# A two-layer cross-attention kernel on eight cores: output turned by two plain transposes per batch, and idle products in TensorE's waits

**Profiler page.** The page is one execution under the profiler, slowest core; times in us unless marked ns, Lnnn a source line. Parts: engine busy times, 40 slices in busy tenths (PEclk is TensorE's granted clock), DMA queues, the critical chain, the costliest instruction groups (busy, mean ns, idle before and its releaser), DMA issues. The chain is left out here.

```text
span 294.4 us, 6971 instructions; the slowest of 8 cores (289.9 to 294.4 us)
## 1 busy us (share of the span) xinstructions
PE 266.9 (91%) x2465; PEld 167.7 (57%) x2470; DVE 223.4 (76%) x467; ACT 192.2 (65%) x404; POOL 155.7 (53%) x213
## 2 busy tenths in 40 slices
PE   8689999989999999999998877668799899999995
PEld 8655555656667576665665674226673367644442
DVE  2558789878998989989898674999659415788663
ACT  6135887867788788787777549997222573556653
POOL 8139917218979797897781513555037001207771
PEclk9799999999999999999999999999799999999999
DMA  7747575736283836576420000000003000000000
GB/s 128 190 112 174 145 211 160 153 119 178 66 216 97 210 98 178 163 177 186 111 58 2 2 2 0 1 0 2 1 0 108 3 2 0 3 0 1 2 0 36
DMA packets 26004, 24.27 MB, mean 82 GB/s; under 512 B 4145, under 2 KB 23794, under 8 KB 25970
## 3 DMA queue, kind: packets, MB, share of 16 engines
q1 hardware_dynamic: 21072, 18.91, 24.6%
q0 software_dynamic: 1008, 3.34, 4.6%
q10 hardware_dynamic: 3890, 1.57, 2.3%
HBM read 16.33 MB, written 7.34 MB: 80 GB/s over the span
## 5 line engine op out<-in xcount | busy, mean ns | idle before, releaser
L902 DVE TENSOR_REDUCE M<-PS 128x8 bf16<-128x1024 f32 x72 | 87.3, 1217 | 7.3 <-PE PS L581 6.8
L777 ACT ACTIVATE PT<-PS 128x512 f32<-128x512 f32 x144 | 82.5, 600 | 13.7 <-PE PS L600 12.2
L600 PE MATMUL PS<-QDW,KPB 97*128 97x512 f16 x144 | 54.3, 386 | 3.3 <-DMA QDW<-MT 2.6
L627 PE MATMUL PS<-PT,VR 128*25 128x128 f32 x1152 | 38.9, 274 | 0.1
L1074 PE MATMUL PS<-onesf 128*128 128x128 f32 x254 | 37.4, 300 | 1.4 <-DVE onesf L1062 1.1
L1074 PEld LDWEIGHTS PS<-onesf 128*128 128x128 f32 x254 | 34.1, 211 | 3.6 <-issue 2.3
L627 PEld LDWEIGHTS PS<-PT,VR 128*25 128x25 f32 x1152 | 29.4, 104 | 2.4 <-issue 1.9
L581 PE MATMUL PS<-KD,HL 32*128 32x512 f16 x144 | 28.0, 385 | 1.8 <-ACT HL L753 0.8
L1524 POOL TENSOR_TENSOR HLE<-HE,HH 128x512 f16<-128x512 f32 x15 | 17.3, 1159 | 19.2 <-ACT HH L1640 19.0
L600 PEld LDWEIGHTS PS<-QDW,KPB 97*128 97x128 f16 x144 | 13.4, 97 | 22.4 <-issue 17.0
L438 POOL TENSOR_SCALAR NWT<-STATS 128x4 f32<-128x4 f32 x14 | 2.7, 195 | 43.0 <-DVE KD L881 24.3
(11 more groups left out here) (223 smaller groups left out, 573.3 us busy)
## 6 DMA issues: line engine op xcount, KB each, us to landing
k_scratch<-HL SPq DMA_DIRECT2D x27, 128.0 KB, 3.1
q_scratch<-HL SPq DMA_DIRECT2D x27, 128.0 KB, 3.8
KPB<-k_scratch SPq DMA_DIRECT2D x9, 384.0 KB
QDW<-q_scratch SPq DMA_DIRECT2D x36, 96.0 KB
CX<-in_ctxT SPq DMA_DIRECT2D x9, 256.0 KB, 4.8
X<-in_x SPq DMA_DIRECT2D x6, 256.0 KB, 4.7
w_raw<-in_w POOLq DMA_DIRECT2D x6, 256.0 KB, 5.6
w_raw<-in_w POOLq DMA_DIRECT2D x3, 320.0 KB, 4.5
```

The lines of the kernel that those rows point to most:

```text
L600: nc.tensor.matmul(bank[2 + g % 2], KP[u][0:MROW + 1, g, tok], QD[u][0:MROW + 1, g, :, tok], start=first, stop=True).then_inc(st_mm, 1)
L627: ins = nc.tensor.matmul(bank[4][32 * c:32 * c + VS, half * S:(half + 1) * S], values[:, start:start + VS], PT[:, b % 2, n // HG, n % HG * ...
L777: nc.scalar.activation(PT[:, b % 2, g, :], bank[2 + g % 2], ACT.Exp, scale=SCALE).then_inc(exped, 1)
L902: nc.vector.tensor_reduce(M[:, b % 2, 2 * HG * half:2 * HG * (half + 1)], PS[:, at:at + 1024].rearrange("p (h t) -> p h t", t=S), AX.X, AL ...
```

**Starting point.**

- median of 3 runs: 295.68 us (293.49, 295.68, 322.89)
- the profiled execution: 296.17 us, its slowest core's span 294.4 us
- spans of the eight cores: 289.9 to 294.4 us
- mean granted clock of the cores: 0.982 to 0.994
- TensorE (PE) busy: 266.9 us, 91%
- VectorE (DVE) busy: 223.4 us, 76%
- ScalarE (ACT) busy: 192.2 us, 65%
- GpSimd (POOL) busy: 155.7 us, 53%

**Reference program.**

```python
x = x + xattn0(layernorm(x), ctx, ctx)      # "layer 0"
x = x + ffn0(layernorm(x))                  # the dense stage
x = x + xattn1(layernorm(x), ctx, ctx)      # "layer 1", masked
x = x + moe1(layernorm(x))

def xattn(q, k, v):
    scores = einsum('bhqd,bhkd->bhqk', qh, kh) / sqrt(DK)
    out = einsum('bhqk,bhkd->bhqd', softmax(scores), vh)
    return out.transpose(0, 2, 1, 3).reshape(b, s, d) @ Wo.T + bo

def ffn0(x):                                # two maxima over ALL of the tensor
    xq = fake_quant(x, sigmoid(clip_x) * max(abs(x)) / 127)
    h = silu(xq @ Wg.T) * (xq @ Wu.T)
    return fake_quant(h, sigmoid(clip_down) * max(abs(h)) / 127) @ Wd.T
```

**Change tried.** The output of a batch was turned by two float32 products with the 72 used columns of the identity; now it is turned by two plain transposes of 128 columns each, and VectorE reads 9 of every 16 columns. Idle products are added at the end of layer 0 (one, three and one in its last three steps, two more behind the dense weights' turning), four more ahead of the dense stage's second maximum, one inside each maximum, one more behind the second and two between the first and the second part of the down product.

```diff
--- before.py
+++ after.py
@@ -104,7 +104,6 @@
         head_mask = columns[:, 6:6 + HG]
         packedb = sb("packedb", [P, P + 2 * HG * P], BF16)
         identb = packedb[:, 0:P]
-        used_rows = identf.rearrange("p (c j v) -> p c j v", j=2, v=HV)[:, :, :, 0:VW]
         maskS, maskT = packedb[:, P:P + HG * P], packedb[:, P + HG * P:]
         onesf = sb("onesf", [P, P])
         bor = sb("bor", [1, 2, D])
@@ -213,9 +212,10 @@
         WEIGHTS_FROM = B - 1
         LEAD = 9
         WARM_PIECE = 5
-        WARM_START, WARM_FILL, WARM_LAST, WARM_FFN, WARM_DOWN, WARM_L1, WARM_MOE = 20, 3, 13, 7, 7, 4, 5
+        WARM_START, WARM_FILL, WARM_LAST, WARM_FFN, WARM_DOWN, WARM_L1, WARM_MOE = 20, 3, 15, 7, 8, 4, 5
         WARM_AFTER_DOWN, WARM_STEP, WARM_TAIL, WARM_HEAD = 17, 1, 2, 2
-        WARM_MAXIMA = 15
+        WARM_MAXIMA, WARM_ROW, WARM_QUANT = 19, 1, 2
+        WARM_END = {1: 1, 2: 3, 3: 1}
 
         def layer(L):
 
@@ -636,9 +636,8 @@
                             wait(pe, m_kept, min(b + TL + 1, nb))
                             wait(pe, normed, b)
                             for half in range(2):
-                                ins = nc.tensor.matmul(bank[6][:, half * NP * VW:(half + 1) * NP * VW],
-                                                       OT[:, b % 2, half * S:(half + 1) * S], used_rows,
-                                                       start=True, stop=True)
+                                ins = nc.tensor.transpose(bank[6][:, half * S:(half + 1) * S],
+                                                          OT[:, b % 2, half * S:(half + 1) * S], identf)
                             ins.then_inc(turned, 1)
 
                         def turn_normed(b):
@@ -694,6 +693,8 @@
                                 warm(WARM_STEP)
                             if alive(t_):
                                 scores_T(t_, 0)
+                            if first and s == LAST - 1:
+                                warm(WARM_END[3], bank[5][:, 0:P])
                             if alive(o - 2):
                                 project_out(o - 2)
                             if not first and o == nb:
@@ -724,8 +725,14 @@
                                 ffn_weights_tensor(pe)
                             if alive(t_):
                                 scores_T(t_, 3)
+                            if first and s == LAST - 2:
+                                warm(WARM_END[2], bank[5][:, 0:P])
                             if alive(o - 1):
                                 turn_normed(o - 1)
+                            if first and s == LAST - 3:
+                                pe.wait_ge(kept, len(PIECES))
+                                pe.wait_ge(low, len(LOWS))
+                                warm(WARM_END[1], bank[5][:, 0:P])
                             if alive(o):
                                 turn_out(o)
                             if not first and o >= nb - 1:
@@ -886,7 +893,7 @@
                             dve.wait_ge(turned, b + 1)
 
                             wait(dve, of_turned, b - 1)
-                            out = bank[6][:, 0:H * VW].rearrange("p (h v) -> p h v", v=VW)
+                            out = bank[6][:, 0:2 * S].rearrange("p (h v) -> p h v", v=HV)
                             nc.vector.reciprocal(REC[:, b % 2, :].unsqueeze(2), out[:, :, DK:DK + 1]).then_inc(recd, 1)
                             dve.wait_ge(recd, b + 1)
                             nc.vector.tensor_tensor(OQ[:, b % 2, :].rearrange("p (h d) -> p h d", d=DK), out[:, :, 0:DK],
@@ -1356,6 +1363,7 @@
 
                             pe.wait_ge(part, 1)
                             nc.tensor.transpose(amax_bank[0:1, 0:P], AMX[:, which, 0:1], identf).then_inc(amax_row, 1)
+                            warm(WARM_ROW)
                             pe.wait_ge(amax_top, which + 1)
                             nc.tensor.matmul(amax_bank[:, P:P + 1], onesf[0:1, :], AMX[0:1, which, 1:2],
                                              start=True, stop=True).then_inc(whole, 1)
@@ -1400,6 +1408,8 @@
                         whole_amax(1, h_max, h_all)
                         warm(WARM_DOWN)
                         for n, i in enumerate(range(NI)):
+                            if n == 1:
+                                warm(WARM_QUANT)
                             pe.wait_ge((h_first, h_ints, h_first)[i], (1, 1, 2)[i])
                             for b in range(OB):
                                 ins = nc.tensor.matmul(bank[b][:, 0:D], HQ[0:ROWS[i], i, b * S:(b + 1) * S],
```

**Effect.** The edit saved 0.79% of the run time.

The changed kernel takes 293.74 us (median), against 295.91 us for the kernel before over the same runs: the ratio is 0.9921, with a 95% interval of 0.990 to 0.9941, so it is 1.7 to 3.0 us faster, 2.3 us in the middle. All ratios leave out slow executions, such as the one of 322.89 us before the change. The profiled execution took 295.55 us, and its cores' spans are 288.4 to 293.7 us at granted clocks of 0.994 to 1.000.

The account below looks back on a forecast made before the run. TensorE's order of work was taken to set layer 0's pace, VectorE's maxima close behind. From 295.7 us, 4.5 for the shorter turning and 0.3 for the clock were subtracted, giving 290.9 us; range 287.5 to 294.3.

Parts of the forecast that it names:

- the clock's part: Around the second maximum: holding the full clock speeds up idle products above all and 12 small products, 0.3 us.
- The price of the turning: Turning of a batch's output on TensorE: two transposes take about 0.38 us, where four passes took 0.56.
- The step that failed: Layer 0's about 28 steady batches: each keeps 0.1 to 0.15 us of the shorter turning, 3.5 us in all.
- VectorE's maxima nearly bind: Layer 0: VectorE, busy for 37.41 of 40 us with two maxima per batch, is close behind TensorE.
- Layer 1: Layer 1's four batches: 0.2 us saved on each by the shorter turning, less what some of them hide.
- The rival in which the idle products delay the work: Maxima pace layer 0, shorter turning gives nothing, 16 added idle products (3.7 us) delay work: about 299 us; no separate chance.

**Why the prediction was too high on the gain, and why it was partly right.**

The forecast was 290.9 us, a gain of 4.8, with a range of 287.5 to 294.3; 293.74 was measured, a gain of 2.3 us (ratio 0.9921). The direction held and the measured time lies in the range, but the gain was less than half of that forecast, and both of its parts were sized wrongly: one too high, one too low. That the sum stayed in the range is in part luck, as the second error made up for some of the first: with the clock's part at the forecast 0.3 us, the 1.0 us of the transposes alone would have given about 294.6, outside it.

**The main cause of the outcome: turning a batch's output by two plain transposes gave 1.0 us in place of 4.5.** With the transposes alone the kernel was 1.0 us faster (ratio 0.9965, 0.9931 to 0.9999). The rest of the gain is TensorE's clock: with the idle products alone the kernel was 1.5 us faster (0.9948, 0.9915 to 0.9981), where 0.3 had been forecast.

**The price of the turning was right.** It counted 0.38 us for two transposes in place of 0.56 for four passes; the trace has 0.38.

**The step that failed: 0.1 to 0.15 us per batch kept in layer 0, 3.5 us in all.** On cores at full clock, layer 0 up to the first maximum went from 155.60 to 154.89 us with the transposes alone, 0.7 us, of which 0.2 stand behind the last batch. In the steady part four batches took 17.58 us before and 17.48 after, about 0.03 per batch. The prediction counted with VectorE's maxima as the only other limit and said nothing of ScalarE, which was busy for 31.6 of 40 us. But the turning stands in a stretch of TensorE's order that begins with a batch's fourth transposed-score product (the product whose result ScalarE exponentiates) and ends with the second of the next batch, and that one may start only when ScalarE has read the fourth's bank. Over the same stretch ScalarE copies a piece of a later batch's operands, copies the turned, divided output of the batch before and makes the fourth exponential. In the timeline of core 3, before:

```profile
85.36 0.38 PE L600 MATMUL PS<-QDW,KPB 97*128 97x512 f16 x1
...
85.56 0.63 ACT L761 COPY VR<-PS 128x512 f32<-128x512 f32 x1 [0.30 <-PE PS L553]
...
85.69 0.56 PE L639 MATMUL PS<-packed,OT 128*128 128x72 f32 x4
86.07 0.27 ACT L801 COPY OF<-PS 128x128 f32<-128x128 f32 x1
...
86.22 1.31 ACT L777 ACTIVATE PT<-PS 128x512 f32<-128x512 f32 x2
...
86.96 0.38 PE L600 MATMUL PS<-QDW,KPB 97*128 97x512 f16 x1
```

and after:

```profile
84.65 0.38 PE L600 MATMUL PS<-QDW,KPB 97*128 97x512 f16 x1
...
84.85 0.62 ACT L768 COPY VR<-PS 128x512 f32<-128x512 f32 x1 [0.29 <-PE PS L553]
...
85.51 1.12 ACT L784 ACTIVATE PT<-PS 128x512 f32<-128x512 f32 x2
...
86.18 0.39 PE L600 MATMUL PS<-QDW,KPB 97*128 97x512 f16 x1
```

The stretch is 1.60 us before (85.36 to 86.96) and 1.53 after (84.65 to 86.18); in the step with four transposes of the input it is 1.63 in both (89.28 to 90.91, and 88.52 to 90.15). TensorE's own work in it was as long as ScalarE's chain, so shortening TensorE's side alone gave a wait.

In one step of four it is VectorE that took the saving, because the first score product of the next batch waits for the maximum before it. Before (core 5), the four passes end at 81.96, the maximum at 82.02, and the product starts at 82.08:

```profile
80.82 1.20 DVE L902 TENSOR_REDUCE M<-PS 128x8 bf16<-128x1024 f32 x1
...
81.40 0.56 PE L639 MATMUL PS<-packed,OT 128*128 128x72 f32 x4
...
82.08 0.39 PE L581 MATMUL PS<-KD,HL 32*128 32x512 f16 x2
```

After (core 2), the transposes end at 81.82, the maximum at 82.06, and the product starts at 82.11, all of the saving spent in waiting:

```profile
80.85 1.21 DVE L909 TENSOR_REDUCE M<-PS 128x8 bf16<-128x1024 f32 x1
...
81.44 0.38 PE L639 MATMUL PS<-packed,OT 128*128 128x128 f32 x2
...
82.11 0.39 PE L581 MATMUL PS<-KD,HL 32*128 32x512 f16 x2 [0.30 <-DVE M L909]
```

How the two limits stand to each other shows when they are taken away. In the table, the kernels' four steps from one first score product to that of four batches later (batches 16 to 20, on a core without a delay), in us:

| | four passes | two transposes |
|---|---|---|
| as it is | 17.58 | 17.48 |
| maxima over half of the tokens | 17.05 | 17.00 |
| the last exponential of a batch halved too | 16.98 | 16.31 |

With the maxima short, VectorE out of the way, the kernels with four passes and with transposes were equal (0.9834 and 0.9847 of the kernel before). With the last exponential halved as well, the transposes took 0.13 to 0.18 us off every step, and layer 0 was 4 to 5 us shorter on the quickest cores (146.2 to 146.6 us with the passes, 141.6 to 142.3 with the transposes). That is the size the prediction had in mind. So it is shown that ScalarE's chain absorbs the saving once the maxima are short. In the kernel as it is, the maxima hold another 0.5 us of every four steps, before and after, so a shorter exponential alone need not free the saving; that was not tried, and the share of each limit in the full kernel stays open.

ScalarE's price fits what the Trainium skill states in "VectorE: DVE Perf Modes", in the section on the TRN2 errata: from PSUM to SBUF, 172 cycles plus one per column at 1.2 GHz. By that page an estimate is 0.57 us for 512 columns and 0.36 for 256; the traces have 0.60 and 0.41, so halving the columns takes off a third of the time, not half, and the measurement decides.

**VectorE's maxima nearly bind, as the prediction said.** Short maxima alone were worth 4.9 us to the kernel before, and took the heaviest step from 4.61 to 4.36 us.

**Layer 1: 0.2 us for each of four batches were counted, 0.8 us.** It gave 0.31 (73.08 to 72.77), 0.08 per batch. No run was made on what took the rest.

**The clock: 0.3 us counted, 1.5 measured.** The step said that a full clock around the second maximum speeds up idle products above all, and priced that at 0.3. But the 17 idle products behind the down product have a fixed count, 34 passes: on core 0, at half clock for 3.5 us of that row, they took 5.69 us, and at full clock 4.01, and layer 1's first transpose stands behind them. Cores at half clock there (0, 1 and 7) needed 12.4 to 12.5 us from the second maximum's turning to layer 1, and cores at full clock 10.5. The core whose rows the prediction used was at half clock for a shorter time (a mean of 0.74 for 5 us), which ended before those idle products began, and took 10.60 us for the stretch. With 8 products there in place of 17, a core at half clock took 10.79 us against 10.4 on cores that fell for the shorter time, so most of the loss ran through them. Nothing was said of layer 0's end, since the core looked at was at full clock there; cores 1, 6 and 7 were not, and took 6.3 to 6.4 us from the weights' turning to the first maximum, against 5.0 at full clock and 5.20 after. With the products around the second maximum left out, three cores fell there again, but the time (ratio 0.995, 0.9903 to 0.9997) does not tell how the gain divides between the two places.

**The rival in which the idle products delay the work** held for 0.15 to 0.3 us, on cores that were at full clock anyway (155.16 us up to the first maximum with the whole change, 154.89 with the transposes alone), not for 3.7.

**What to carry to other kernels.**

When engines hand buffers back and forth, a saving on one of them counts only if its stretch between two handoffs is longer than every other's over the same stretch: measure that stretch (here 1.60 us for TensorE and about as much for ScalarE), not the busy share, before pricing a shorter operation, and look for the next limit behind it (here VectorE's maxima). The Trainium skill's "Perfetto Trace Analysis" says in "Identifying the Most-Contended Engine" that TensorE's matmul busy share is not a good measure of how close it is to its limit; this case agrees, as TensorE was busy for 39.68 of 40 us and yet 0.2 us less work per batch gave it 0.4 us more idle time in those 40 us and only 0.1 us for every four batches. And a fixed number of idle products on the way to the next stage is work like any other when the clock is halved, so look at every core's clock at each stage's end, not at that of one core.

**What the runs showed of the hardware that was not expected.**

- TensorE's clock fell after waits that had looked harmless. Before, the longest wait of TensorE around the second maximum was 1.23 us on core 0 (behind it waits of 0.37, 0.53 and 0.39), and it went to half clock there, as cores 1 and 7 did, and cores 2, 4 and 5 for a shorter time. With idle products put in and the waits at 0.34 and 0.70 us, no core fell. Per execution 2.8 cores had a mean clock under 0.99 before and 0.05 after.
- Which cores fall differs between the cores of one kernel with the same waits: before, core 6 had the same 1.23 us wait as core 0, stayed at full clock and took 10.47 us for the stretch where core 0 took 12.51.
- Four float32 passes with 72 columns took 0.56 us and two with 128 columns took 0.38: the narrower product was not the cheaper one.
